# The last sequence's result: normed in halves, x1 added by VectorE, stored by plain transfers

## The diff under test

For the last sequence alone, TensorE signals after the second tile of the last down block, too (`summed`). VectorE takes the moments of tiles 0 and 1, then of 2 and 3; GpSimd makes the scale and shift of each half; ScalarE norms each half; VectorE adds `tmp` (x1) to each half of `xn` in SBUF; SyncE stores each half (256 KB) with a plain transfer and waits for both. GpSimd's adding transfer of the last sequence goes. The other 31 results are stored as before, and x1 of the last sequence is still stored first by `save_x1`.

```diff
+        s_end = {n: ctx.enter_context(nc.semaphore(f"end_{n}"))
+                 for n in ("summed", "moments", "norm", "normalised", "added", "stored")}
 # SyncE
+            def store_result(i, s):
+
+                ts = slice(2 * s, 2 * s + 2)
+                sp.wait_ge(s_end["added"], s + 1)
+                sp.dma_start(out[i].rearrange("(t p) d -> p t d", p=P)[:, ts, :], xn[:, ts, :]).then_inc(s_end["stored"], 16)
+
+            def last(i):
+                store_result(i - 2, 0); store_result(i - 2, 1)
+                sp.wait_ge(s_end["stored"], 32)
 # GpSimd
+            def norm_half(s):
+
+                ts = pair(s)
+                pool.wait_ge(s_end["moments"], s + 1)
+                G.tensor_scalar(fnm[:, ts], fmv[:, ts, 0], -1.0, 0.0, ALU.mult, ALU.add)
+                own.do(G.tensor_scalar(fve[:, ts], fmv[:, ts, 1], 1.0, EPS, ALU.mult, ALU.add))
+                own.do(G.tensor_tensor(frstd[:, ts], fve[:, ts], mhalf[:, ts], ALU.pow))
+                own.do(G.tensor_tensor(fnm[:, ts], fnm[:, ts], frstd[:, ts], ALU.mult))
+                G.tensor_tensor(fnm[:, ts], fnm[:, ts], held[:, ts], ALU.add).then_inc(s_end["norm"], 1)
             def last(i):
-                norm_out(); add_result(i - 2); result_stored()
-                settle_g()
+                norm_half(0); norm_half(1)
                 own.settle()
 # ScalarE
+            def final_half(s):
+                act.wait_ge(s_end["norm"], s + 1)
+                for t in (2 * s, 2 * s + 1):
+                    ins = A.activation(xn[:, t, :], acc[s][:, (t % 2) * D:(t % 2 + 1) * D], ACT.Identity,
+                                       bias=fnm[:, t:t + 1], scale=frstd[:, t:t + 1])
+                ins.then_inc(s_end["normalised"], 1)
             def last():
                 begin("last")
-                final_norm()
-                settle_g()
+                final_half(0); final_half(1)
 # VectorE
+            def half_moments(s):
+                if s == 0:
+                    dve.wait_ge(s_end["summed"], 1)
+                else:
+                    dve.wait_ge(sem["acc_ready"], 1)
+                ts = (2 * s, 2 * s + 1)
+                for t in ts:
+                    ins = V.bn_stats(fst6[:, t, :], acc[s][:, (t % 2) * D:(t % 2 + 1) * D])
+                own.do(ins)
+                for t in ts:
+                    ins = V.bn_aggr(fmv[:, t, :], fst6[:, t, :])
+                ins.then_inc(s_end["moments"], 1)
+
+            def add_half(s):
+                ts = pair(s)
+                dve.wait_ge(s_end["normalised"], s + 1)
+                V.tensor_tensor(xn[:, ts, :], xn[:, ts, :], tmp[:, ts, :], ALU.add).then_inc(s_end["added"], 1)
             def last():
                 begin("last")
-                final_moments()
-                settle_g()
+                half_moments(0); half_moments(1); add_half(0); add_half(1)
 # TensorE
-            def down(j):
+            def down(j, last_half=None):
...
+                    if t == 1 and last_half is not None:
+                        ins.then_inc(last_half, 1)
...
-                down(10); down(11); settled("last_split")
+                down(10); down(11, s_end["summed"]); settled("last_split")
```

More of the change, by code:

```diff
@@ L572, in _ @@
             drain(SEQS)
+            last(SEQS + 1)
         @block.gpsimd
```

## The program it belongs to

```python
x = L0_attn_x                                         # (32, 512, 256) fp32
x = x + layernorm(attn(layernorm(x), ...))            # q projection, RoPE, SSD mixer, projection out
x = x + layernorm(ffn(layernorm(x), ...))             # shared SwiGLU + 16 experts, top 4 in 2 of 4 groups

# ffn, cut to its end
h = silu(g) * u                                       # 12 blocks of 128 hidden channels in the kernel
hw = h * combine
out = shared_out + einsum('esh,ehc->sc', hw, down_w)

def layernorm(x, eps=1e-05):
    return (x - mean(x)) / sqrt(var(x) + eps)         # over the 256 channels
```

## The kernel as it stood

| what | value |
|---|---|
| time, median of 3 | 3097.95 us (3097.56 to 3101.03) |
| profiled execution, its own time | 3097.12 us |
| its span in the trace | 3095.5 us |
| granted TensorE clock, mean | 0.992 of full speed |
| PE, PEld busy | 3013.1 us (97%), 2563.6 us (83%) |
| DVE, ACT, POOL busy | 2401.3, 1911.0, 2052.0 us |
| last 12 matmuls into `acc` (timeline) | 3079.66 to 3081.48 us |
| VectorE's four aggregates (timeline) | 3083.09 to 3083.47 us, 0.38 together |
| GpSimd's five operations of the norm (timeline) | 3083.56 to 3085.68 us |
| DMA queue of SyncE (hardware) | 136608 packets, 210.05 MB |
| DMA queue of GpSimd (software) | 16896 packets, 16.78 MB |

### Its profile

The page is one execution under the profiler, slowest core; times in us unless marked ns, Lnnn a source line. Parts: engine busy times, 40 slices in busy tenths (PEclk is TensorE's granted clock), DMA queues, the critical chain, the costliest instruction groups (busy, mean ns, idle before and its releaser), DMA issues. The chain is left out here.

```text
span 3095.5 us, 65583 instructions
## 1 busy us (share of the span) xinstructions
PE 3013.1 (97%) x21248; PEld 2563.6 (83%) x21248; DVE 2401.3 (78%) x5232; ACT 1911.0 (62%) x4117; POOL 2052.0 (66%) x2311
## 2 busy tenths in 40 slices
PE   5799999999999999999999999999999999999997
PEld 4688888888888888888888888888888888888876
DVE  5877887778887778887778887778787778877763
ACT  5566665666666566666556666566666666666562
POOL 2477666677666677666677666776666776666774
PEclk8999999999999999999999999999999999999998
DMA  3122222222222222222222222222222232222222
GB/s 127 42 70 90 75 79 64 68 68 89 75 67 69 71 74 82 79 68 62 65 88 79 79 69 61 68 89 78 80 62 68 68 89 75 77 67 68 68 77 48
DMA packets 153546, 227.35 MB, mean 73 GB/s; under 512 B 30624, under 2 KB 98976, under 8 KB 153504
## 3 DMA queue, kind: packets, MB, share of 16 engines
q1 hardware_dynamic: 136608, 210.05, 21.2%
q0 software_dynamic: 16896, 16.78, 3.5%
HBM read 174.87 MB, written 35.13 MB: 68 GB/s over the span
## 5 line engine op out<-in xcount | busy, mean ns | idle before, releaser
L659 POOL TENSOR_TENSOR hidL<-hid,hidH 128x512 fp32r<-128x512 f32 x384 | 559.5, 1457 | 166.8 <-ACT hidH L914 159.0
L914 ACT CAST hidH<-hid 128x512 fp32r<-128x512 f32 x384 | 236.9, 617 | 430.4 <-POOL hid L654 366.5
L1130 DVE SCALAR_TENSOR_TENSOR xc<-apb,cw,xc 128x511 f32<-128x511 f32 (+2 forms) x576 | 428.1, 748 | 77.3 <-ACT xc L834 49.2
L1626 PE MATMUL acc<-WDH,hidH 128*128 128x256 f32 x1536 | 456.3, 297 | 7.4 <-POOLq L661 4.4
L1626 PE MATMUL acc<-WDH,hidL 128*128 128x256 f32 x1536 | 429.5, 280 | 0.0
L1626 PE MATMUL acc<-WDL,hidH 128*128 128x256 f32 x1536 | 429.3, 279 | 0.0
L654 POOL TENSOR_TENSOR hid<-hid,cb 128x512 f32<-128x512 f32 x256 | 346.9, 1355 | 40.1 <-POOL zs L630 13.1
L1253 DVE TENSOR_TENSOR hid<-hid,fpb 128x512 f32<-128x512 f32 x384 | 259.9, 677 | 98.8 <-PE fpb L1448 87.7
L1448 PE MATMUL fpb<-fTh,UH 128*128 128x512 f32 x768 | 336.5, 438 | 0.0
L1448 PE MATMUL fpb<-fTh,GH 128*128 128x512 f32 x768 | 317.3, 413 | 0.4 <-DVEq L1041 0.4
L852 ACT ACTIVATE seg<-seg,acs 128x128 f32<-128x128 f32 x1024 | 313.4, 389 | 3.8 <-POOL seg L614 3.3
(11 more groups left out here) (191 smaller groups left out, 8624.0 us busy)
## 6 DMA issues: line engine op xcount, KB each, us to landing
seg<-acs_row SPq DMA_DIRECT2D x128, 512.0 KB, 4.4
cb<-c_row SPq DMA_DIRECT2D x512, 128.0 KB, 2.9
xsP<-in_x SPq DMA_DIRECT2D x32, 512.0 KB, 3.6
xc<-qrot SPq DMA_DIRECT2D x32, 512.0 KB, 3.3
xc<-in_x SPq DMA_DIRECT2D x32, 512.0 KB, 4.3
out<-xc SPq DMA_DIRECT2D x32, 512.0 KB, 2.9
out<-xn POOLq DMA_DIRECT2D x32, 512.0 KB, 6.3
ZL_loaded<-in_wzx_t SPq DMA_DIRECT2D x2, 512.0 KB, 4.6
```

Source lines behind the costliest of these rows:

```text
L659: own.do(G.tensor_tensor(hidL[:, j % 2, :], hid[:, j % 2, :], hidH[:, j % 2, :].bitcast(fp32), ALU.subtract))
L914: A.copy(hidH[:, j % 2, :], hid[:, j % 2, :]).then_inc(sem["hidden_high"], 1)
L1130: ins = V.scalar_tensor_tensor(xc[:, b, s:], src[:, 0:T - s], cw[:, b, TAPS - 1 - s:TAPS - s], xc[:, b, s:], ALU.mult, ALU.add)
L1626: ins = nc.tensor.matmul(dst, l[:, w, tk], r[:, j, :], start=j == 0 and t % 2 == 0 and n == 0, stop=j == HB - 1 and n == 2, skip_group_che ...
```

## Expected

TensorE (97% busy) bounds the span, but only the serial chain behind its last matmul changes: store 6.5 to about 2.7, dispatch 0.3 gone, halves gain 1.1, add costs 0.8; about 4.4 off 3097.95 gives 3093.4 us, range 3091.2 to 3095.8.

## Timing with the edit

The edit hardly moved the run time (-0.22%).

| | before | the change |
|---|---|---|
| median, first comparison | 3097.32 us (10 runs, one of them 4921.77) | 3089.65 us (10 runs, 3088.2 to 3093.84) |
| ratio, first comparison | 1 | 0.9978, interval 0.997 to 0.9987 |
| profiled execution, its time and span | 3097.12, 3095.5 us | 3089.51, 3087.5 us |
| median, second comparison, made later | 3097.24 us (21 runs) | 3093.04 us (11 runs, 3090.07 to 3094.1) |
| ratio, second comparison | 1 | 0.9985, interval 0.9976 to 0.9994 |

The ratios are those of fast runs alone, without the execution that took 4921.77 us, so they are not exactly the quotients of the medians.

What follows compares the result with a forecast made beforehand.

Steps and rivals of the forecast that it cites:

- the place of the gain: Behind TensorE's last matmul, the only place where the change was said to act; about 4.4 us saved there.
- the serial chain: After the last matmul: VectorE's moments, GpSimd's five small operations, ScalarE's four norms, then the store, running alone.
- nothing overlaps the end: After the last matmul one chain runs alone up to the store's landing, with nothing else left to overlap.
- 0.3 of dispatch delay: Before the last store's issue: GpSimd's 0.3 us of dispatch delay was to go.
- 1.1 for the halves: Split norm at the end: 0.1 us gained at GpSimd and 1.0 at ScalarE, whose second half costs half of 1.93.
- 0.8 for the add: Before the last store: VectorE's new add of 128x512, 0.7 us with a 0.1 hand-over.
- GpSimd bounds the split norm: Last sequence's norm: two GpSimd passes of about 1.8 us each end at 3085.6 against 3085.68, gaining 0.1.
- the landing: SyncE's last plain store of 256 KB: lands 2.5 to 2.9 us after its issue, near 3090.3 instead of 3094.6.
- The sum's 2.7: Last store, issue to landing: 6.5 us becomes about 2.7 in the sum.
- what follows the landing: The 0.9 us between the last store's landing and the span's end; the sum took nothing off it.
- a gain above 0.2%: At the end: store lands in 2.0, the 0.9 us behind it vanishes, 6.3 us go, time 3091.6; chance 0.14.
- the starting point: Whole kernel before the change: 3097.95 us, from which about 4.4 us, or 0.14%, were to be saved.

## Afterwards

### Why the prediction was wrong

The prediction was 3093.4 us, in a range of 3091.2 to 3095.8, with no change beyond 0.2% as the likeliest case. It had the place of the gain and the serial chain right, but its sum was too small in two terms, and its range had no term for the scatter between comparisons. The first comparison gave 3089.65 us (ratio 0.9978), outside the range; a second gave 3093.04 (ratio 0.9985, interval 0.9976 to 0.9994), inside it.

**The main cause.** The gain lies behind the first matmul of the last down block. From there to the end the kernel before took 15.84 us (15.48 in a copy of it that only declared six unused semaphores), the change 10.39 and, profiled again, 10.44. The largest part is the last transfer: 512 KB added in DRAM by GpSimd's queue landed 6.5 us after its issue, 256 KB stored plainly by SyncE 2.1. With one plain store of 512 KB, no halves, and one whole add by VectorE ahead of the store, the tail was 12.86 us. The halves then take 2.47 more: ScalarE's last part 0.9 (8.01 to 7.11 behind the block's first matmul), the add and its hand-over about 0.7 (1.23 to 0.69, and 0.2 between ScalarE and VectorE), the landing 0.8 (2.9 to 2.1). With the halves and the adding store, the tail was 13.6.

**Right: nothing overlaps the end, so each microsecond there counts.** The stretch was serial in both traces.

**Right up to the last store's issue, with two errors that cancel.** From 8.45 us behind the block's first matmul, the prediction took off 0.3 of dispatch delay and 1.1 for the halves, and put on 0.8 for the add: 7.85. It was 7.86. ScalarE's end moved by 0.93 (8.04 to 7.11) where 1.1 was said, and from ScalarE's end to the issue it is 0.75 us instead of 0.41, where 0.5 more was said.

**Right in kind, near by luck: GpSimd bounds the split norm.** It was said to gain 0.1 us, and finished 6.06 us after the last block's first matmul instead of 6.02. That closeness hides two errors. Without VectorE's add beside it the split norm finished at 5.7 (5.68 with the adding store, 5.69 with the first add held back), 0.3 earlier than the kernel before; the add, which the prediction did not see there, cost 0.37 of it. That GpSimd is the bound shows in the change's second execution: TensorE's granted clock was 0.66 of full speed in the last block, against 1.00 in the first execution, so the second half's moments were ready 0.4 us later behind the block's first matmul, and the tail was 10.44 all the same.

**Failed, a term of the sum: the landing.** "I take 2.5 to 2.9" for 256 KB; it was 2.1. From x1's store of 512 KB at 2.9 nearly all was taken as fixed, but half the bytes took 0.8 us off. The sum's 2.7 was 0.6 us too much, the largest error in it.

**Failed, a term of the sum: what follows the landing.** The 0.9 us between landing and the span's end were kept whole in the sum; with SyncE waiting instead of GpSimd only 0.4 stayed, so 0.5 more went.

**Not seen: time outside the span.** Whole time less span has a median of 1.67 us in the kernel before and 2.0 in the change, which takes back 0.3. It was 1.69 with one plain store and 1.76 with the halves and the adding store, so most of the growth is in neither alone; what of the two stores or the split adds makes it was not tested. Net: 5.45 less 0.3 is 5.1 us, against 4.4 forecast. Against the shorter tail of the copy with unused semaphores (15.48) it would be 4.8.

**Failed: the range and the chances.** The prediction gave a gain above 0.2% a chance of 0.14, by a way in which "the small store lands in 2.0 and the 0.9 us behind the landing vanishes, so that 6.3 us go". The sum's own terms make 6.0 of that (4.4, 0.7 and 0.9), less than 0.2%; the landing went that way, what follows it half of the way. Even so the 5.1 us make 3092.2 from the median of 3097.32, and not 3089.65. Another 0.6 us of the miss is the starting point, 3097.95 from three runs. The other 2.6 us of the first comparison lie ahead of the last block in its pair of traces and did not come again: profiled again, the same kernel reached its last block at 3080.56 us instead of 3077.11, and the kernel before reached it at 3079.66. The range was built from the uncertainty of the sum alone, while eleven runs of the change in the second comparison spread over 4 us, and its medians in the two comparisons lie 3.4 us apart. The two intervals overlap between 0.9976 and 0.9987, 4.0 to 7.4 us of 3097, and the tail's 5.1 lies inside. What made the 2.6 us stays open. Seven of the change's ten runs in the first comparison lie below 3090.2 us and one of eleven in the second, so it is more than the chance of a single execution; no run here separates the chip, the time of measuring and the start of the program.

The Trainium skill, "DMA: Bandwidth & Descriptors", section "SWDGE vs HWDGE vs iDMA", says that accumulating within a transfer is to be had only from GpSimd's software path. By that rule the add had to leave the transfer before SyncE could store; no run here tried an adding transfer from SyncE. What the runs show is the price of the pair: a plain store of 512 KB by SyncE landed in 2.9 us and an adding one by GpSimd in 5.9 to 6.5, as it began to move bytes about 1.0 us later and moved them at 205 GB/s at most, against 330 to 380. How much of that is the queue and how much the addition, no run here shows; a plain store by GpSimd's queue would.

### What to carry to other kernels

At the very end of a kernel a transfer is all on the path: with the addition moved from GpSimd's transfer to VectorE, and SyncE storing plainly, the last landing fell from 6.5 to 2.9 us at 512 KB and to 2.1 at 256 KB, for an add of 0.7 us per half. Halves pay there through everything behind the bottleneck, even where the bottleneck itself (GpSimd's norm, done at 6.02 and 6.06 us) gains nothing. A gain of 5 us in 3097 is hardly larger than the 3.5 us between two comparisons of the same pair (7.7 and 4.2), so its size is read from the tail in the trace, and its forecast needs a range that holds the scatter as well as the sum.

### What the runs showed of the hardware

- VectorE's add of two SBUF operands (128x512, 0.69 us) holds up GpSimd. In the change GpSimd's multiply of two columns starts 0.18 us into the add, takes 0.57 us in place of 0.20 and ends just after it (3082.90 and 3082.84). It took 0.56 in the second execution of the change, 0.20 in both executions with the add held back, and 0.20 with no add. Holding the add back shortened the tail by 0.3 us in the traces; the medians, 3093.04 both, do not resolve it. The Trainium skill, "GPSIMD Engine Reference", section "8. Key points", states that GpSimd shares its SBUF interfaces with VectorE and that an instruction with two SBUF inputs contends; these traces agree, for an add with two such inputs. No run here put a VectorE instruction with one SBUF input in its place.
- A plain store from SBUF to DRAM by SyncE landed 2.9 us after its issue at 512 KB and 2.1 at 256 KB; one of 512 KB that adds, by GpSimd's queue, took 6.5, 6.3 and 5.9 in three executions.
- In one text of one kernel the last block began at 3077.11 in one execution and at 3080.56 in another, and most of the difference (2.28 us) was there by the first sequence's x1 store, at 115.86 and 118.14. TensorE's granted clock from 50 to 100 us was 0.88 of full speed in the earlier one and 0.80 in the later one. From 0 to 50 us it was 0.88 and 1.00, and another kernel's execution with 0.88 there had its x1 store at 118.01 all the same. What sets that was not tested.
